# A graph-network kernel: block products kept out of the ticks between batches, the node pipeline two ticks longer

### What does this kernel compute?

```python
h = jnp.maximum(_layernorm(x, axis=-1), 0.0)
# graph network on h
msg = h[src]
msg = jax.nn.relu(msg @ W1a.T) @ W1b.T
sums = jax.ops.segment_sum(msg, dst, num_segments=n)
cnt = jax.ops.segment_sum(jnp.ones((msg.shape[0], 1), msg.dtype), dst, num_segments=n)
agg = layer_norm(sums / jnp.maximum(cnt, 1.0), ln1_g, ln1_b)
fx = layer_norm(h + (h - agg) * w, ln2_g, ln2_b)
out = jnp.concatenate([fx, agg], axis=1)
return x + jax.nn.relu(out @ W2a.T) @ W2b.T
```

### Which lines change?

Products of a batch were spread over 30 ticks, three thirds of 10 from tick 14 on, and so stood in the three ticks between the applies of two batches too. Now each third is spread over 9 ticks, from ticks 13, 22 and (of the next batch) 3. The second root of a node tile goes on ScalarE from its step 8 to 9, a tick behind the variance's step 8 on VectorE; what follows moves by one tick and the last step by two, so a lane is taken again after 19 ticks, not 17. A raw tile's statistics are a tick earlier, and its later steps one or two ticks later. The dense sum is added a tick later.

```diff
--- before.py
+++ after.py
@@ -144,9 +144,9 @@
         for i, t in enumerate(fresh):
             start[t] = begins(r + 1) + 6 + i * (9 if len(fresh) > 2 else 14)
             if t > 1:
-                start[t] = max(start[t], start[t - 2] + 17)
+                start[t] = max(start[t], start[t - 2] + 19)
     T_LAST = begins(NP)
-    free = [start[t] + 17 for t in range(done[NP - 1] - 2, done[NP - 1])]
+    free = [start[t] + 19 for t in range(done[NP - 1] - 2, done[NP - 1])]
     free = dict(zip((done[NP - 1] % 2, 1 - done[NP - 1] % 2), free)) | {2: T_LAST, 3: T_LAST}
     after = {}
     for t in range(done[NP - 1], NT):
@@ -156,17 +156,17 @@
             after[t] = max(after[t], min(T_LAST + CH * (s + 1 - NM), END) - 1)
         lane[t] = min(free, key=lambda q: (max(free[q], after[t]), -q))
         start[t] = max(free[lane[t]], after[t], start[t - 1] + 2)
-        free[lane[t]] = start[t] + 17
-    TICKS_ALL = start[NT - 1] + 18
+        free[lane[t]] = start[t] + 19
+    TICKS_ALL = start[NT - 1] + 20
     before = [None] * NT
     for t in range(NT):
         turn[t] = lane[:t + 1].count(lane[t])
         before[t] = max((i for i in range(t) if lane[i] == lane[t]), default=None)
-        assert before[t] is None or start[t] >= start[before[t]] + 17
+        assert before[t] is None or start[t] >= start[before[t]] + 19
         assert t == 0 or start[t] > start[t - 1]
 
     def nodes_at(p):
-        return [(t, p - start[t]) for t in range(NT) if 0 <= p - start[t] < 18]
+        return [(t, p - start[t]) for t in range(NT) if 0 <= p - start[t] < 20]
 
     def sums_after(t):
         r = next((r for r in range(NP) if done[r + 1] > t), NP)
@@ -176,14 +176,16 @@
     NBUILD = 3 * DN * NP
     build_at = {}
+    SPAN = (TICKS - 3) // 3
     for b in range(NBUILD):
         r, h, j = build_of(b)
-        p = begins(r - 1) + 14 + TICKS // 3 * h + TICKS // 3 * j // DN
+        p = (begins(r) + 3 if h == 2 else begins(r - 1) + 4 + SPAN * (h + 1)) + SPAN * j // DN
         build_at[p] = build_at.get(p, []) + [b]
 
     def applies_at(p):
@@ -742,16 +744,16 @@
                             turn_agg(t, q)
                         if o == 7:
                             mix(t, q)
-                        if o == 11:
+                        if o == 12:
                             turn_fx(t, q)
-                        if o == 13:
+                        if o == 14:
                             hidden(t, q)
-                        if o == 15:
+                        if o == 16:
                             project(t, q)
                     g, o = raw_at(p)
-                    if o == 6:
+                    if o == 7:
                         turn_raw(g)
-                    if o == 8:
+                    if o == 10:
                         multiply_raw(g)
                     for b in build_at.get(p, ()):
                         build(b)
@@ -966,22 +968,22 @@
                             scale_sum(*at)
                         if o == 6:
                             scale_agg(*at)
-                        if o == 8:
+                        if o == 9:
                             std_mix(*at)
-                        if o == 10:
+                        if o == 11:
                             scale_mix(*at)
-                        if o == 12:
+                        if o == 13:
                             scale_fx(*at)
-                        if o == 14:
+                        if o == 15:
                             relu_hidden(*at)
                     g, o = raw_at(p)
                     if o == 3:
                         raw_std(g)
-                    if o == 5:
+                    if o == 6:
                         raw_h(g)
-                    if o == 7:
+                    if o == 8:
                         raw_keep(g)
-                    if o == 9:
+                    if o == 11:
                         raw_relu(g)
                     if p in convert_at:
                         b = convert_at[p]
@@ -1355,16 +1357,16 @@
                         s, k = chunk_at.get(p, (0, -1))
                         if k == 1 and s:
                             add_chunk(s - 1)
-                        if p == END:
-                            add_chunk(NS - 1)
                         for r in range(NP):
                             if p == combine_tick(r) + 1:
                                 sum_dense(r)
-                            if p == combine_tick(r) + 4:
+                            if p == combine_tick(r) + 5:
                                 add_dense(r)
                                 shift(r)
                             if p == combine_tick(r) - 6:
                                 ready_spot(r)
+                        if p == END:
+                            add_chunk(NS - 1)
                         for t, o in nodes_at(p):
                             at = t, lane[t], turn[t]
                             if o == 2:
@@ -1375,12 +1377,12 @@
                                 weigh_h(*at)
                             if o == 8:
                                 mix_stats(*at)
-                            if o == 9:
+                            if o == 10:
                                 mix_norm(*at)
-                            if o == 16:
+                            if o == 18:
                                 residual(*at)
                         g, o = raw_at(p)
-                        if o == 2:
+                        if o == 1:
                             raw_stats(g)
                         if o == 4:
                             raw_scale(g)
```

### What did one profiled run look like?

How to read it: one execution, slowest core, us unless ns; L and a number is a source line. 1 busy time by engine, 2 the same in 40 slices (tenths; PEclk the granted TensorE clock), 3 DMA queues, 4 the chain that set the end, 5 groups by cost and what they waited for, 6 DMA issues and landing times.

```text
span 1554.5 us, 37293 instructions
## 1 busy us (share of the span) xinstructions
PE 1398.5 (90%) x10331; PEld 1047.2 (67%) x10331; DVE 1098.2 (71%) x4614; ACT 1096.0 (71%) x2667; POOL 1150.5 (74%) x1181
## 2 busy tenths in 40 slices
PE   3634999999999999999999999999999999999996
PEld 3533677777767777777777776777677677767675
DVE  5879677677677677677777777777677777767654
ACT  4937677777777777777777777777777777777753
POOL 7778777777777777777777777777777777777772
PEclk9965899999999999999999999999999999999997
DMA  8831122222222222222222222222222222222221
GB/s 215 230 84 40 50 57 66 63 60 63 63 59 64 62 61 62 63 60 61 63 62 60 61 63 60 60 63 62 60 61 62 59 60 62 61 60 62 64 62 37
DMA packets 97425, 106.83 MB, mean 69 GB/s; under 512 B 24486, under 2 KB 78490, under 8 KB 97226
## 3 DMA queue, kind: packets, MB, share of 16 engines
q0 software_dynamic: 37472, 76.82, 19.1%
q1 hardware_dynamic: 59754, 27.67, 6.4%
HBM read 91.58 MB, written 12.82 MB: 67 GB/s over the span
## 4 chain that ended last, share of the span: by engine, by line
PE 63%; DVE 16%; ACT 12%; issue 5%; ACTq 2%; DVEq 1%; DMA 0%; SPq 0%
PE ps L712 25%; PE ps L701 14%; ACT blocks L875 9%; PE ps L690 9%; DVE ones_hot L1228 3%; PE ps L664 2%; PE ps L659 2%; PE ps L642 2%; PE ps L682 2%; DVE ones_hot L1227 2%; DVE gh L1235 1%; PE ps L660 1%; PE ps L606 1%; ACT nodes L885 1%; PE ps L651 1%
## 5 line engine op out<-in xcount | busy, mean ns | idle before, releaser
L535 POOL DMA_INDIRECT gh<-messages,idx x1107 | 1086.0, 981 | 357.6 <-issue 326.7
L875 ACT CAST blocks<-ps 128x396 f32 (+1 forms) x1470 | 750.6, 511 | 270.8 <-PE ps L701 150.8
L712 PE MATMUL ps<-mem,blocks 128*128 128x385 bf16 x3430 | 730.2, 327 | 0.0
L701 PE MATMUL ps<-ones_hot 128*128 128x396 bf16 (+1 forms) x1470 | 443.0, 333 | 67.8 <-ACT blocks L875 38.3
L1228 DVE TENSOR_SCALAR ones_hot<-iota_r,key 128x396 bf16<-128x396 f16 (+1 forms) x1470 | 455.5, 338 | 6.2 <-PE ps L701 5.8
L712 PEld LDWEIGHTS ps<-mem,blocks 128*128 128x128 bf16 x3430 | 334.5, 98 | 171.1 <-issue 1.0
L690 PEld LDWEIGHTS ps<-gh 128*128 128x128 f32 x2342 | 407.4, 194 | 56.8 <-DMA gh<-messages,idx 4.0
L690 PE MATMUL ps<-gh 128*128 128x64 f32 x2342 | 413.2, 260 | 3.3 <-DMA gh<-messages,idx 3.0
L701 PEld LDWEIGHTS ps<-ones_hot 128*128 128x128 bf16 x1470 | 155.2, 110 | 135.0 <-DVE ones_hot L1228 63.3
L1227 DVE TENSOR_SCALAR ones_hot<-iota_l,idx 128x128 bf16<-128x128 bf16 x490 | 127.9, 261 | 1.8 <-PE ps L701 1.5
L1235 DVE TENSOR_TENSOR gh<-iota_n,key 128x320 f32<-128x320 f32 (+1 forms) x219 | 110.4, 504 | 1.2 <-issue 1.2
(11 more groups left out here) (199 smaller groups left out, 1514.7 us busy)
## 6 DMA issues: line engine op xcount, KB each, us to landing
gh<-messages,idx POOLq DMA_INDIRECT x1107
nodes<-in_x_dram SPq DMA_DIRECT2D x95, 64.0 KB
out_dram<-nodes SPq DMA_DIRECT2D x95, 64.0 KB
mem<-in_x_dram SPq DMA_DIRECT2D x13, 448.0 KB
messages<-mem SPq DMA_DIRECT2D x12, 448.0 KB, 3.6
messages<-blocks SPq DMA_DIRECT2D x2, 448.0 KB, 3.1
mem<-in_x_dram,idx POOLq DMA_INDIRECT x54
gh<-in_src_dram SPq DMA_DIRECT2D x1, 768.0 KB
```

The source lines that it names most:

```text
L535: return nc.gpsimd.indirect_dma_start(out=gat[:, s % 4, k * D:(k + 1) * D], out_offset=None, in_=table, in_offset=bass.IndirectOffsetOnAxi ...
L701: nc.tensor.matmul(psA[b % 2][:, 0:n], low[:, j, :], R[:, b % NSEL, 0:n], start=True, stop=True).then_inc(built, 1)
L712: last = nc.tensor.matmul(psD, A[:, hi, 0:DCOL], parts[:, hi, 0:3 * D + 1], start=hi == 0, stop=hi == NT - 1)
L875: nc.scalar.copy(A[:, hi0:hi1, ds(at, DWIN)], psA[b % 2][:, 0:n].rearrange("p (i c) -> p i c", c=DWIN)).then_inc(taken, 1)
```

### How long did it take before?

| what | before |
| --- | --- |
| median of 3 runs | 1558.23 us (1558.13 to 1558.49) |
| profiled execution's own time | 1556.59 us |
| its span | 1554.5 us |
| TensorE matmul busy | 1398.5 us, 90% |
| VectorE busy | 1098.2 us, 71% |
| ScalarE busy | 1096.0 us, 71% |
| GpSimd busy | 1150.5 us, 74% |
| block copies, L875, ScalarE | x1470, mean 511 ns |
| block products, L701, TensorE | x1470, mean 333 ns |
| applies, L712, TensorE | x3430, mean 327 ns |
| one-hot tiles, L1228, VectorE | x1470, mean 338 ns |
| node root, L909, ScalarE | x98, mean 294 ns, idle before 75.7 us |

### What happened to the run time?

Change in run time: +2.7%.

The changed kernel takes 1600.18 us (median of 4 runs, 1599.24 to 1601.76), the kernel before 1558.18 us (4 runs, 1556.43 to 1558.49): ratio 1.0273, 95% interval 1.0255 to 1.0291. It is 42 us slower; 1545 us was forecast.

What follows compares the result with a forecast made beforehand. The prediction took TensorE to bound the kernel, with some 65 us to be had. Its terms, 24 + 10 + 4 - 14 - 8, sum to 16 us less; it gave 1545 us, range 1528 to 1566.

Steps and rivals of the forecast that it cites:

- the denser copies: Block products in 27 ticks a batch, not 30, with ScalarE needing about 0.7 us per copy behind a copy: 8 us lost.
- TensorE sets the pace, at most some 65 us are to be had: From 420 to 1500 us TensorE is busy 1032 of 1080 us; idle time and pipeline drains offer some 65 us, 6%.
- It waits for ScalarE's copies and for VectorE's one-hot tiles: TensorE's waits, 420 to 1500 us: 20.9 us for ScalarE's copies of block products, 16.0 us for VectorE's one-hot tiles.
- The empty gap saves 0.68 us a batch, 24 us: Ticks between two batches: moving five products away saves a copy wait and its drain, 0.68 us, at most 24 us in 35 batches.
- The slack in the mixture's and the raw tile's steps gives 14 us: ScalarE's variance wait, 53.1 us, mostly goes with a tick of slack: 10 us gained; the raw tick gives perhaps 4 us.
- The second third starts in tick 22, where the 66th apply is still to come, and that costs 0.4 us a batch, 14 us: Tick 22: two copies wait for the 66th apply to free their part of the blocks; 0.4 us a batch, 14 us lost.
- The other side: Denser thirds and tick-22 collision each cost a full copy, 1 us a batch together; gap gives half: about 1568 us; slower 0.26.
- The tail's two extra ticks are empty: End of the kernel: the two ticks added to the tail hold no work; no cost was entered for them.

### Why was the prediction wrong?

The main cause of the 42 us (1600.18 us, before 1558.18 us; 1545 us was forecast) is the new place of the block products. With the products put back on their old ticks, and everything else as changed, the kernel took 1545.93 us; with them on the new ticks 1600.18 us. So the move costs 54 us, and the new node steps give 12 us back. With the node steps as they were the same move cost 72 us. The step of the prediction that failed is its price for the denser copies, 8 us; they cost about 69 us. The price is paid by TensorE, which waits at a product for ScalarE's copy of the product two before it. A batch has 32 ticks, of which 0 to 2, the gap, have no applies; its products come in thirds of 14. Let the delay of a batch be the sum of the times by which its matmuls start later than usual for their kind. It is 5.55 us in the changed kernel and 3.68 us with the products on their old ticks; of the 1.87 us between them, 1.61 us are at products, and in the changed kernel the copy was the last condition for 3.80 of the 3.83 us of late products. Of the 245 products that start over 0.1 us late in the 25 batches measured, 244 start 0.14 to 0.15 us after the end of that copy.

Behind it stand two things. The first is density: 42 products in 27 ticks instead of 30. ScalarE makes a copy behind a copy every 0.69 us. The program has such a copy wait for the one ahead; a node step, which has no such wait, follows a copy after 0.39 us, and no run took the wait out. A tick with two products asks for two of them beside the node's and raw tile's steps. Four placements in 27 ticks took 1571, 1580, 1586 and 1600 us, one in 29 ticks 1557 us, the one in 30 ticks, with products in the gap, 1546 us, all with the same node steps. The second is where the thirds start: the copies of the second third must wait for the 66th apply, which frees their part of the blocks, and it stands in the tick in which the third now starts. With the second third a tick later the kernel took 1571.16 us, 29 us less than as changed. But with the products of each third in the rhythm 2,1,2,1,... (not 2,2,1,2,1,...) the same step was worth only 6 us. How much of the 54 us belongs to each can't be said from these runs; they interact.

Point by point:

- *TensorE sets the pace, at most some 65 us are to be had.* Right for what could be gained, but nothing bounded the loss. The steady stretch had ScalarE at 793 of 1080 us and 75 us more in waits of copy for copy, and that should have been read as the second limit of any denser schedule.
- *It waits for ScalarE's copies and for VectorE's one-hot tiles.* The second half was misread from the waits. At late products the one-hot tile was mostly ready microseconds ahead (4.1 us in the median of the changed kernel), also where the profile names VectorE; the start follows the end of ScalarE's copy by 0.14 us. Nearly all of that wait is ScalarE's, and moving products closer makes it worse.
- *The empty gap saves 0.68 us a batch, 24 us.* The size held: ticks 0 to 2 shrank by 1.29 us, of which four products are 0.66 us (the prediction counted five) and 0.63 us are saved. But the products cost more elsewhere than their 0.165 us each. Spread over 29 ticks, with the gap still empty, they brought 1.3 us of new delay a batch with them, and the kernel took 1556.94 us, 11 us more than with products in the gap. The gap has few matmuls, but ScalarE copied in it: it was idle there for 0.35 of 2.40 us a batch in the kernel before, and for 0.99 of 1.11 us in the changed one.
- *The slack in the mixture's and the raw tile's steps gives 14 us.* Right: with the products on their old ticks the new steps gave 12 us, and ScalarE's wait for the variance fell from 53.1 to 5.1 us. With the products moved too it stayed at 42.7 us. The steady batches gave more, 0.65 us each or 23 us in 35, and about 12 us went again at the end, where TensorE waited for gathers and its granted clock fell to half earlier.
- *The second third starts in tick 22, where the 66th apply is still to come, and that costs 0.4 us a batch, 14 us.* Right mechanism, and the price on the spot was near: the third product is late by 0.54 us a batch, some 19 us in 35 batches, and this went when the third started a tick later. The whole kernel gained 29 us by that, as later ticks lost less too. The fourth product is late by another 0.54 us, but this stayed with the later start and went with the alternating rhythm (which had 0.42 us at the fifth product instead): it comes from two ticks of two products in a row, which belongs to the next point.
- *Denser copies cost 8 us.* This is the step that failed. Without ticks 1 to 3 and 22 to 24, the delay is 4.17 us a batch, against 2.19 us with the products on their old ticks: 1.98 us more, 1.7 us of it at products, in 35 batches 69 us. Ticks 1 to 3 give 1.07 us of delay back, ticks 22 to 24 take 0.96. The prediction priced a few late copies. It should have added up ScalarE's demand in two ticks: three copies at 0.69 us are 2.1 us, four where two ticks of two products follow each other 2.8 us, and the node and raw steps stand between them, against some 2.5 us that two ticks of TensorE last. With that little left, a wait of ScalarE reaches TensorE.
- *The other side: denser thirds and the collision with the apply cost 1 us a batch together and the gap gives half, 1568 us.* It named the two reasons, at a third of their size (1.98 and 0.96 us, 2.9 us a batch together); the gap gave what was forecast. The terms of the main forecast add up to 16 us less, 1542 us, and not to the 1545 us given.
- *The tail's two extra ticks are empty.* For the changed kernel it held nearly: from the start of the last batch on it took 67.6 us, before 66.6 us.

A copy takes 511 ns in the mean, and 0.69 us pass from copy to copy where each waits for the one before. The Trainium skill (VectorE: DVE Perf Modes, The TRN2 errata) prices a ScalarE operation from PSUM to SBUF at 172 cycles of 1.2 GHz and one a column. By that an estimate for the 396 columns of a copy is 473 ns, 7% under the measured mean.

### What carries over to other kernels?

Before moving work out of ticks that look poor for one engine, ask what the engine at the other end of its buffers does there: here the gap was where ScalarE caught up, and with two buffers a product can be only two ahead of the copies. Whether a third buffer would have carried the work over to other ticks, no run shows. Add up the second engine's demand over two or three consecutive slots, with what passes between back-to-back steps, not over the whole batch: ScalarE was 71% busy overall and still had no room in ticks with two products. Ask also which waits between those steps the program itself put there. Change the slack of a dependent chain and the placement of the bulk work one at a time; here the first alone made the kernel 0.75% faster, and the second hid it.

### What did the runs show of the hardware?

The gain of the node steps was partly lost at the end, where TensorE's granted clock fell earlier. These are the busy times by stretches of the kernel with the new node steps and the products on their old ticks (start and end of the stretch, its length, TensorE's matmuls and weight loads, VectorE, ScalarE, GpSimd); the third number from the right is the granted clock, of which 1.00 is 2.4 GHz and 0.50 is 1.2 GHz:

```profile
1480.00:1505.00 25.00, 19.89 (x145) 13.45 (x144) 7.39 (x30) 4.27 (x11) 18.90 (x21) 1.00 0.24 62
1505.00:1510.00 5.00, 4.74 (x29) 4.28 (x30) 2.13 (x6) 0.28 (x1) 3.78 (x5) 0.58 0.25 65
1510.00:1544.00 34.00, 22.77 (x81) 17.03 (x81) 13.74 (x72) 13.72 (x40) 5.26 (x6) 0.50 0.11 27
```

And this is TensorE's timeline ahead of the fall (L692 adds the gathered tiles):

```profile
1500.90 0.43 PE L692 MATMUL ps<-gh 128*128 128x64 f32 x2
1501.17 0.28 PE L657 MATMUL ps<-ident,nodes 128*128 128x128 f32 x1
1502.18 0.43 PE L692 MATMUL ps<-gh 128*128 128x64 f32 x2 [0.72 <-DMA gh<-messages,idx]
1504.82 0.43 PE L692 MATMUL ps<-gh 128*128 128x64 f32 x2 [2.21 <-DMA gh<-messages,idx]
```

The last batch has no further products to make. TensorE caught up with GpSimd's gathers there, waited 5.1 us for them in eight waits between 1470 and 1508 us (1.4 us in two waits in the same part of the kernel before), and at 1505.8 us its clock went to half and stayed there for the last 38.4 us. In the kernel before 20.0 us of the end are at half clock, in the changed one 27.0 us. From the start of the last batch on, the kernel with the products on their old ticks took 78.8 us, the one before 66.6 us. That the waits brought the clock down is likely from the order of events; no run isolated it.
